# A mixture of experts on one core: 16 blocks of 256 rows and 8 of 128 in place of 24 of 256, fixed regions per expert, ranks from products with ones, rows scattered as f32

## What was changed

- The 24 blocks of 256 rows become 16 blocks of 256 (PAIRS) and 8 of 128 (SINGLES). Every stage of a block takes its height r as an argument.
- Each expert owns a fixed region of 2176 rows of the scatter buffer, which with spare blocks has 19,200 rows of 1 KB in place of 6144. The row where a block starts comes from a table (brow), which SyncE reads into a register before each load.
- The zero fill of this buffer is issued by ScalarE after the first attention, in place of SyncE at the start.
- The routing picks experts by the logits, without waiting for the softmax. A row's place comes from a chain of products with ones on TensorE that begins with the start of the expert's region. The scatter starts when the places are known; the tables of the blocks are worked out after that.
- Rows are scattered as f32 straight from X (the split of X into halves before the scatter goes). The expert stage transposes f32, 4 transposes per block of 256 in place of 8; ScalarE evicts them as bfloat16 (after the GELU of the block before, in its order) and VectorE subtracts for the float16 half.

```diff
-SLOT_BLOCKS = B * P * TOP // SW + E
-SLOTS = SLOT_BLOCKS * SW
+PAIRS = B * P * TOP // SW
+SINGLES = E
+BLOCKS = PAIRS + SINGLES
+CAP = B * P + P
+SPARE = E * CAP
+SPARE_PAIRS = PAIRS - (2 * B * P * TOP // SW + 1 - E + 1) // 2
+ROWS = SPARE + SPARE_PAIRS * SW + SINGLES * P
+GROUPS = ((0, B),)
...
-        xs = nc.dram_tensor("x_by_slot", (SLOTS, 2 * D), BF16).ap()
-        ys = nc.dram_tensor("y_by_slot", (SLOTS, D), F32).ap()
+        xs = nc.dram_tensor("x_by_slot", (ROWS, D), F32).ap()
+        ys = nc.dram_tensor("y_by_block", (PAIRS * SW + SINGLES * P, D), F32).ap()
...
-            sp.wait_ge(r_zero, 1)
-            sp.dma_start(xs.rearrange("(n p) w -> p n w", p=P), zrow.unsqueeze(1).broadcast_to([P, SB * ST, 2 * D])).then_inc(r_zero, 16)
...
+            def row(n, w):
+                return sp.value_load(brow[0:1, bass.ds(n, 1)], min_val=0, max_val=ROWS - w)
+
+            def fload(n, p, r, old):
+                at = row(n, r * P)
                 if old:
                     sp.wait_ge(f_turn, n - 1)
-                sp.dma_start(e_xb[p].rearrange("p (r w) -> p r w", r=ST),
-                             xs[bass.ts(n, SW), :].rearrange("(r p) w -> p r w", p=P)).then_inc(f_ld[p], 16)
-
-            def fstore(n, half, p):
+                sp.dma_start(e_xb[p][:, 0:r * D].rearrange("p (r d) -> p r d", r=r),
+                             xs[bass.ds(at, r * P), :].rearrange("(r p) d -> p r d", p=P)).then_inc(f_ld[p], 16)
+
+            def fstore(n, p, r):
+                at = n * SW if r == 2 else n * P + PAIRS * (SW - P)
                 sp.wait_ge(f_yev, n + 1)
-                sp.dma_start(ys[bass.ts(n, SW), :].rearrange("(r p) d -> p r d", p=P),
-                             e_y[p].rearrange("p (r d) -> p r d", r=ST)).then_inc(f_st[p], 16)
-
+                sp.dma_start(ys[bass.ds(at, r * P), :].rearrange("(r p) d -> p r d", p=P),
+                             e_y[p][:, 0:r * D].rearrange("p (r d) -> p r d", r=r)).then_inc(f_st[p], 16)
+
+            sp.wait_ge(x_conv, 2 * B)
+            sp.wait_ge(r_meta, 1)
             sp.wait_ge(r_scat, 16 * TOP * B)
-            sp.wait_ge(r_ca, 1)
-            fload(0, 0, 0, False)
-            fload(1, 0, 1, False)
-            with sp.Fori(1, SB // 2) as i:
-                fload(2 * i, i, 0, True)
-                fload(2 * i + 1, i, 1, True)
-                fstore(2 * i - 2, i, 0)
-                fstore(2 * i - 1, i, 1)
-            fstore(SB - 2, 0, 0)
-            fstore(SB - 1, 0, 1)
+            fload(0, 0, 2, False)
+            fload(1, 1, 2, False)
+            with sp.Fori(1, PAIRS // 2) as i:
+                fload(2 * i, 0, 2, True)
+                fload(2 * i + 1, 1, 2, True)
+                fstore(2 * i - 2, 0, 2)
+                fstore(2 * i - 1, 1, 2)
...
+            def scatter(g, b0, nb):
+
+                pool.wait_ge(r_slot, g + 1)
+                for b in range(b0, b0 + nb):
+                    pool.wait_ge(r_x, b + 1)
+                    for k in range(TOP):
+                        pool.indirect_dma_start(xs, bass.IndirectOffsetOnAxis(ap=slotI[:, k * B + b:k * B + b + 1], axis=0),
+                                                X[:, b, :], None).then_inc(r_scat, 16)
 
             pool.wait_ge(r_zero, 17)
-            pool.wait_ge(r_meta, 1)
-            for b in range(B):
-                if b % NG == 0:
-                    pool.wait_ge(r_split, b // NG + 1)
-                for k in range(TOP):
-                    pool.indirect_dma_start(xs, bass.IndirectOffsetOnAxis(ap=slotI[:, k * B + b:k * B + b + 1], axis=0),
-                                            xhl[:, b].rearrange("p h d -> p (h d)"), None).then_inc(r_scat, 16)
+            for g, (b0, nb) in enumerate(GROUPS):
+                scatter(g, b0, nb)
...
+            def prefix(g, b0, nb):
+
+                end = b0 + nb
+                cols = slice(b0 * E, end * E)
+                pe.wait_ge(r_cr, 8)
+                mm(bank[6][:, cols].rearrange("p (b e) -> p b e", b=nb), onesb[:], basec[:].unsqueeze(1).broadcast_to([P, nb, E]),
+                   start=True, stop=False, skip_group_check=True)
+                for k in range(TOP):
+                    M = Mb[:, k * P:(k + 1) * P]
+                    if k == 0:
+                        pe.wait_ge(r_first, g + 1)
+                    else:
+                        pe.wait_ge(r_second, g + 1)
+                    for b in range(end - 1):
+                        lo = max(b0, b + 1)
+                        mm(bank[6][:, lo * E:end * E].rearrange("p (b e) -> p b e", b=end - lo), onesb[:],
+                           M[:, b * E:(b + 1) * E].unsqueeze(1).broadcast_to([P, end - lo, E]), start=False, stop=False,
+                           skip_group_check=True)
+                    last = mm(bank[6][:, cols], trib[:], M[:, cols], start=False, stop=(k == TOP - 1), skip_group_check=True)
+                last.then_inc(r_pos, 1)
...
-            def turn(n, half, p, early):
+            def turn(n, half, p, r, early):
                 pe.wait_ge(f_ld[p], 16 * (half + 1))
                 if not early:
                     pe.wait_ge(f_tev, n)
-                for part in range(2):
-                    dt, one = ((BF16, identb), (F16, identh))[part]
-                    for c in range(DC):
-                        for r in range(ST):
-                            last = nc.tensor.transpose(
-                                bank[6][:].bitcast(dt)[:, ((part * DC + c) * ST + r) * P:((part * DC + c) * ST + r + 1) * P],
-                                e_xb[p].bitcast(dt)[:, (r * 2 + part) * D + c * P:(r * 2 + part) * D + (c + 1) * P], one[:])
+                for c in range(DC):
+                    for t in range(r):
+                        last = nc.tensor.transpose(bank[6][:, c * SW + t * P:c * SW + (t + 1) * P],
+                                                   e_xb[p][:, t * D + c * P:t * D + (c + 1) * P], ident[:])
                 last.then_inc(f_turn, 1)
 
-            def up(n, e, p, early):
+            def up(n, e, p, r, early):
 
                 pe.wait_ge(f_tev, n + 1)
+                w = r * P
                 for m in range(IC):
                     if m % 2 == 0 and not early:
                         pe.wait_ge(f_gelu, 4 * n - 3 + m // 2)
-                    dst = bank[m // 2][:, (m % 2) * SW:(m % 2 + 1) * SW]
+                    dst = bank[m // 2][:, (m % 2) * SW:(m % 2) * SW + w]
                     for c in range(DC):
-                        w = w1x[:, bass.ds(e * (2 * DC * I) + c * I + m * P, P)]
-                        mm(dst, w, e_xT[p][:, c * SW:(c + 1) * SW], start=(c == 0), stop=False)
-                        mm(dst, w, e_xT[p][:, (DC + c) * SW:(DC + c + 1) * SW].bitcast(F16), start=False, stop=False)
+                        wt = w1x[:, bass.ds(e * (2 * DC * I) + c * I + m * P, P)]
+                        mm(dst, wt, e_xT[p][:, c * SW:c * SW + w], start=(c == 0), stop=False)
+                        mm(dst, wt, e_xT[p][:, (DC + c) * SW:(DC + c) * SW + w].bitcast(F16), start=False, stop=False)
                     for c in range(DC):
-                        w = w1x[:, bass.ds(e * (2 * DC * I) + (DC + c) * I + m * P, P)]
-                        last = mm(dst, w.bitcast(F16), e_xT[p][:, c * SW:(c + 1) * SW], start=False, stop=(c == DC - 1))
+                        wt = w1x[:, bass.ds(e * (2 * DC * I) + (DC + c) * I + m * P, P)]
+                        last = mm(dst, wt.bitcast(F16), e_xT[p][:, c * SW:c * SW + w], start=False, stop=(c == DC - 1))
                     if m % 2 == 1:
                         last.then_inc(f_g1, 1)
 
-            def down(n, e, p, early):
+            def down(n, e, p, r, early):
...
-                for r in range(ST):
+                for t in range(r):
                     for m in range(IC):
...
                 last.then_inc(f_g2, 1)
...
+            turn(0, 0, 0, 2, True)
...
-            two(1, 1, True)
-            with pe.Fori(1, SB // 2 - 1) as i:
-                two(2 * i + 1, i + 1, False)
+            up(0, pe.snap(r_down, min_val=0, max_val=E - 1), 0, 2, True)
+            turn(1, 0, 1, 2, False)
+            two(1, 1, (2, 2, 2, 2), True)
+            with pe.Fori(1, PAIRS // 2 - 1) as i:
+                two(2 * i + 1, i + 1, (2, 2, 2, 2), False)
+            two(PAIRS - 1, PAIRS // 2, (2, 2, 1, 1), False)
+            with pe.Fori(PAIRS // 2, BLOCKS // 2 - 1) as i:
+                two(2 * i + 1, i + 1, (1, 1, 1, 1), False)
...
+            act.wait_ge(r_zero, 1)
+            act.dma_start(xs.rearrange("(n p) d -> p n d", p=P), zrow[:].unsqueeze(1).broadcast_to([P, ROWS // P, D])).then_inc(r_zero, 16)
...
-            def x2_part(g):
-                act.wait_ge(r_x, NG * (g + 1))
-                A(xhl[:, NG * g:NG * (g + 1), 0, :], X[:, NG * g:NG * (g + 1), :], ACT.Copy).then_inc(r_hi, 1)
...
-            act.wait_ge(r_r, 2)
-            A(t_probs, t_probs, ACT.Exp).then_inc(r_exp, 1)
-            x2_part(2)
-            x2_part(3)
...
```

(266 more changed lines are left out.)

153 lines of the change are left out of this document (73 added, 80 removed).

## What the kernel has to compute

```python
logits = _gelu(x @ rw1) @ rw2
probs = jax.nn.softmax(logits, axis=-1)
wgt, idx = jax.lax.top_k(probs, TOP_K)
E = w1.shape[0]
out = jnp.zeros_like(x)
for e in range(E):
    Ye = _gelu(x @ w1[e] + b1[e]) @ w2[e] + b2[e]
    Ce = _gelu(b1[e]) @ w2[e] + b2[e]
    for k in range(TOP_K):
        mask = idx[..., k] == e
        active = jnp.any(mask).astype(x.dtype)
        term = jnp.where(mask[..., None], Ye, Ce)
        out = out + active * wgt[..., k:k + 1] * term
```

## Baseline

| what | value |
|---|---|
| time, median of 3 runs | 701.7 us (699.98 to 706.34) |
| the profiled execution | 702.68 us, span 700.6 us |
| granted TensorE clock, mean over the span | 0.862 of full speed |
| busy: PE, DVE, ACT, POOL | 77%, 52%, 40%, 25% of the span |
| chain of waits: PE, DVE, POOL, issue, ACT, DMA | 55%, 14%, 10%, 8%, 8%, 3% |
| 360 to 620 us (expert stage): PE busy | 245.86 of 260 us, clock 0.97 |
| 300 to 335 us (routing): PE busy, DVE busy | 8.16 and 19.71 of 35 us, clock 0.50 |
| 335 to 360 us (scatter): PE busy, POOL busy | 0.00 and 18.91 of 25 us |
| zero fill of the slots | 1 DMA, 6144 KB, issued at 16.9 us, 23.2 us to landing |
| weight pieces | 32 DMAs of 512 KB, 3.3 us to landing |

### Its profile

How to read it: one execution, slowest core, us unless ns; L and a number is a source line. 1 busy time by engine, 2 the same in 40 slices (tenths; PEclk the granted TensorE clock), 3 DMA queues, 4 the chain that set the end, 5 groups by cost and what they waited for, 6 DMA issues and landing times.

```text
span 700.6 us, 15654 instructions
## 1 busy us (share of the span) xinstructions
PE 537.5 (77%) x5374; PEld 436.3 (62%) x5375; DVE 367.8 (52%) x740; ACT 277.9 (40%) x651; POOL 174.6 (25%) x166
## 2 busy tenths in 40 slices
PE   4766789999999998650007999999999999995440
PEld 4644556666667676540005989899898998985110
DVE  0253847878788787456002444353453534541764
ACT  0012547787887878640002323323233232330022
POOL 1800213535353444203760000000000000001773
PEclk9975669999999999755557999999999999998555
DMA  8910012222222232001221011101111011101353
GB/s 284 352 60 0 1 65 94 95 94 94 92 87 98 80 105 70 24 0 45 104 99 52 17 61 46 60 15 60 60 45 60 15 60 60 45 31 46 99 148 106
DMA packets 41708, 53.07 MB, mean 76 GB/s; under 512 B 3920, under 2 KB 37104, under 8 KB 41424
## 3 DMA queue, kind: packets, MB, share of 16 engines
q1 hardware_dynamic: 38272, 42.07, 18.2%
q0 software_dynamic: 3120, 8.52, 3.9%
q10 hardware_dynamic: 288, 2.10, 0.8%
HBM read 33.80 MB, written 18.87 MB: 75 GB/s over the span
## 4 chain that ended last, share of the span: by engine, by line
PE 55%; DVE 14%; POOL 10%; issue 8%; ACT 8%; DMA 3%; ACTq 0%; SPq 0%; POOLq 0%; DVEq 0%
PE bank L793 6%; PE bank L792 6%; PE bank L791 6%; PE bank L771 6%; PE bank L772 6%; PE bank L775 6%; POOL work L437 4%; POOL x_by_slot L421 4%; DVE rmax L1189 3%; ACT work L909 2%; PE bank L669 2%; PE bank L607 2%; PE bank L457 2%; PE bank L757 2%; PE bank L620 1%
## 5 line engine op out<-in xcount | busy, mean ns | idle before, releaser
L1054 ACT ACTIVATE work<-bank,b1s 128x256 f32<-128x256 f32 x192 | 80.5, 471 | 175.9 <-PE bank L775 175.8
L791 PE MATMUL bank<-w_hi_bf_lo_f,XT 128*128 x384 | 104.7, 273 | 0.0
L792 PE MATMUL bank<-w_hi_bf_lo_f,XT 128*128 x384 | 104.7, 273 | 0.0
L793 PE MATMUL bank<-w_hi_bf_lo_f,XT 128*128 x384 | 104.7, 273 | 0.0
L771 PE MATMUL bank<-stage,w_hi_bf_lo_f 128*128 128x256 bf16 x384 | 96.2, 277 | 4.2 <-DVE stage L1422 4.2
L1422 DVE COPY stage<-bank 128x1024 uint16<-128x1024 uint16 x24 | 16.6, 691 | 154.1 <-PE bank L757 154.1
L772 PE MATMUL bank<-stage,w_hi_bf_lo_f 128*128 128x256 f16 x384 | 96.2, 277 | 0.0
L391 POOL TENSOR_TENSOR w_hi_bf_lo_f<-stage,w_hi_bf_lo_f 128x1024 f32 (+1 forms) x32 | 68.2, 2131 | 98.2 <-ACT w_hi_bf_lo_f L968 98.2
L775 PE MATMUL bank<-stage,w_hi_bf_lo_f 128*128 128x256 bf16 x384 | 74.5, 276 | 0.0
L426 POOL DMA_INDIRECT XT<-y_by_slot,zidx x1 | 1.0, 988 | 280.0 <-DMA y_by_slot<-work 280.0
L1434 DVE TENSOR_TENSOR XT<-work,XT 128x1024 f16<-128x1024 f32 x48 | 58.8, 1225 | 1.7
(11 more groups left out here) (244 smaller groups left out, 1179.9 us busy)
## 6 DMA issues: line engine op xcount, KB each, us to landing
stage<-in_w SPq DMA_DIRECT2D x32, 512.0 KB, 3.3
x_by_slot<-w_hi_bf_lo_f SPq DMA_DIRECT2D x1, 6144.0 KB, 23.2
stage<-x_by_slot SPq DMA_DIRECT2D x24, 256.0 KB, 2.8
y_by_slot<-work SPq DMA_DIRECT2D x24, 256.0 KB, 2.2
XT<-in_xT ACTq DMA_DIRECT2D x2, 1024.0 KB, 6.4
X<-in_x SPq DMA_DIRECT2D x1, 2048.0 KB, 11.5
out_x<-X SPq DMA_DIRECT2D x16, 128.0 KB, 1.8
ctxb<-in_ctxT SPq DMA_DIRECT2D x16, 32.0 KB, 2.8
```

The lines of the kernel that those rows point to most:

```text
L791: mm(dst, hi, w[:, 0:D], start=(m == 0), stop=False)
L792: mm(dst, hi, w[:, D:2 * D].bitcast(F16), start=False, stop=False)
L793: last = mm(dst, lo, w[:, 0:D], start=False, stop=(m == IC - 1))
L1054: last = A(e_h[:, m * SW:(m + 1) * SW], bank[m // 2][:, (m % 2) * SW:(m % 2 + 1) * SW], ACT.Gelu, bias=b1s[:, bass.ds(e * IC + m, 1)])
```

## Forecast, written ahead of the run

TensorE was taken to set the expert stage, a VectorE and GpSimd chain the stretch before it. 701.7 - 43 - 11 + 8 + 10 + 2 = about 667, about 658 with half the waits hidden; predicted 661 us, range 644 to 676.

## Timing with the edit

Faster: a run takes 4.6% less time than it did.

The changed kernel takes 670.77 us (median of 4 runs, 668.23 to 672.48) against 702.58 us for the kernel before, a ratio of 0.954 (95% interval 0.9486 to 0.9595): 31.8 us faster. The profiled execution has a span of 669.3 us (700.6 before).

The account below looks back on a forecast made before the run.

Parts of the forecast that it names:

- a gross gain of 43 us: Expert stage: eight blocks of 128 rows in place of eight full ones save 8 x 5.4 = 43 us on TensorE.
- Nine us were forecast by counting steps: Logits to scatter: twelve choices, the chain of ones and three more steps make it about 7 us, 9 us less.
- 56 ns for each short up-product: Expert stage, short blocks: 48 up-products of 128 columns at 56 ns each, 2.7 us per block.
- The late loads: Expert stage: waits of 1 us at each second full block (8 us) and 2.5 us at each second short one (10 us).
- the short block's arithmetic: Expert stage: up-products 2.7 us, 24 down-products 2.6 us, with transposes about 5.5 us per block of 128 rows.
- The two splits of 1.9 us before the last LayerNorm: Before the last LayerNorm: two ScalarE splits (1.9 us) go as well.
- The 2 us forecast for the zero fill: Zero fill of 19,200 KB, at the old rate 73 us, beside the weight loads: expected hidden, costing about 2 us.
- the rival in which its length lands on the path: Fill starves weight and context loads, its 73 us land on the path, loads late: above 760 us; slower kernel 0.02.

## Review

### Why the prediction was right in direction and range, and 10 us too low

The kernel went from 702.58 to 670.77 us; 661 us were forecast, with a range of 644 to 676.

**The main cause is fewer columns on TensorE in the expert stage.** Eight blocks of 128 rows in place of 256 cut that stage from 271.98 to 250.26 us. With the products of the short blocks alone put back to full width it took 275.65 us: the columns are worth 25.4 us, and the rest of the change costs the stage 3.7, its full blocks starting 11.28 us apart in place of 10.92 because of late loads. The forecast had the mechanism right, and a gross gain of 43 us. That gain was there, 42.6 us, once two limits that the next paragraphs name were out of the way.

**The earlier scatter is the second cause, and was forecast well.** Nine us were forecast by counting steps, 9.5 us were measured: the first scatter starts 6.9 us after the last logits in place of 16.4. With the scatter put back behind the block tables that gap was 13.3 us and the kernel took 676.5 us. So about 6 us of the gain come from taking the tables off the path; the rest is put down to the shorter choice by subtraction alone. The scatter's own 39.5 us stayed, and 0.8 us were lost behind it, where 1.0 us now lies between the landing of the last scatter and the first load, in which SyncE reads the table of rows.

**The step that failed: 56 ns for each short up-product.** It was read from eight transposes of 128 columns, which stand at fixed addresses. In the changed kernel the 48 up-products of a short block took 4.26 us, 89 ns each, in place of 2.7 us. There the program works out the address of each weight tile from the expert's register, and the trace shows a register operation of 46 ns in TensorE's queue for each, four for each six products, mostly 124 ns apart: 0.50 us for products that were priced at 0.34. With fixed addresses in these blocks (those of expert 0, so that the blocks give another expert's up-products) the register operations were gone, and the same 48 took 2.69 us, 56 ns each. In the full blocks, with the same operations, the products still started 109 ns apart. Over eight blocks the mis-sized term is 8 x 1.57 = 12.6 us.

**The late loads were seen, and part of them was hidden by the first error.** Forecast were 1 us at each second full block and 2.5 us at each second short one, 18 us in all, of which the final figure of 661 us counted about two thirds. PE's waits for loads came to 5.6 us: about 0.6 us at the full blocks, once 1.8 us at the passage to the short ones, and at most 0.3 us after it, since their slow up-products gave the load time. With fixed addresses the short blocks waited 2.25 to 2.46 us, as forecast. With each load issued one store earlier all these waits went, and the kernel took 665.01 us. With both, a short block took 5.52 us (5.5 forecast) and the kernel 648.97 us. So the short block's arithmetic held once its two limits were gone, and together they cost 20.9 us in the expert stage. That the total came out within 10 us of the forecast is in part luck: a term too small by 12.6 us kept the waits below the 12 us or so that were counted for them.

**The start came out even.** The logits end at 307.55 us in place of 307.70. The two splits of 1.9 us before the last LayerNorm did go: from the transposes that start at 285.50 us before (287.70 after) to those at 301.25 (301.12) it takes 13.42 us in place of 15.75. But at about 160 us the second attention stood 2.2 us later than before (the same router product at 163.26 in place of 161.06 us). The 2 us forecast for the zero fill are not shown by this. From 105 to 117 us the granted clock was 0.72 in the changed kernel's execution and 1.00 in that of the kernel before, while TensorE had been busy for 5.9 of the 6 us ahead of it in both. With the short blocks' products at full width, and the same fill, the clock was 1.00 there, and the same product started at 159.16 us, 1.9 us earlier than before. So the fill's cost lies below what executions differ by, and no run took the fill away. From 68 to 99 us, beside the fill, the DMA share was 0.97 in place of 0.10. The fill landed after 65.8 us, long before the scatter, so the rival in which its length lands on the path did not come about.

**The end stayed.** From the start of the last eviction to the first gather it is 3.0 us in place of 3.7, and to the end of the span 59.0 in place of 59.8.

### What to carry to other kernels

Price a shorter product from products that are fed in the same way. Here, with weight addresses from a register, four register operations mostly 124 ns apart (0.50 us) stood beside six products of 128 columns that took 0.34 us with fixed addresses; beside six of 256 columns (0.65 us) they had not shown. When no wait is named and products still come slowly, count the register operations of their lines. Before halving a stage's work, follow the loads that land just in time for it, since they need not shrink with it: a load of 128 KB took 2.0 us to landing and one of 256 KB 2.7 us, while a block went from 10.92 to 5.52 us at its shortest. Here two limits hid behind each other, and removing one alone gave about a third of what removing both gave. Of the two removals only the earlier loads leave a kernel that can be used (665.01 us). Tables that only a later stage needs belong behind the transfer that the path waits for.

### What the runs showed of the hardware that was not expected

- Products of 128 columns with a weight load each ran 56 ns apart with fixed weight addresses and 89 ns apart on average with addresses from a register, at a granted clock of 1.00 (560 to 600 us in both executions). With addresses from a register there was a register operation of 46 ns in TensorE's queue for each, and in a short block most of these started 124 ns apart; the short blocks with fixed addresses had none.
- Four f32 transposes of a 256-row block cost about what eight of 16 bits had cost: 0.44 us from the start of the first to that of the next product (392.36 to 392.80 us with the loads issued one store earlier) in place of 0.45, and a full block took 10.92 us in the kernel before, and again in the changed kernel with those earlier loads.
- A fill of 19,200 KB by one DMA took 65.8 us. From 69 to 135 us, beside it, the median weight piece of 512 KB took 7.5 us to landing (3.3 us in the kernel before), and no delay of the attentions could be put down to it.
